# Second-chunk norms beside the first matmuls, inner weights in twelve blocks, outer squares and turns at later steps

**Trace summary.** One profiled execution on the slowest core, in us unless ns is written; L12 is line 12 of the kernel. 1 busy time (PEld: TensorE's weight loads), 2 busy tenths in 40 slices (PEclk: granted clock), 3 DMA queues, 4 the chain that ended last, 5 costly groups with the idle time before them and its releaser, 6 DMA issues.

```text
span 2213.1 us, 35216 instructions; the slowest of 8 cores (2204.3 to 2213.1 us)
## 1 busy us (share of the span) xinstructions
PE 1916.6 (87%) x13070; PEld 933.3 (42%) x13312; DVE 1014.0 (46%) x1859; ACT 860.3 (39%) x1419; POOL 843.4 (38%) x878
## 2 busy tenths in 40 slices
PE   2688888847789998999879999889998999879998
PEld 1344444423345554444334444345554444334443
DVE  1356666635588884222212212787884222223333
ACT  1366777635456663111111111456663111112211
POOL 3456666645777771111000003877771111001101
PEclk8899999978799999999889999999998999889999
DMA  9523333363110001673005550110001673016722
GB/s 189 139 66 80 78 77 77 77 124 74 35 45 12 21 19 30 105 114 64 15 10 77 78 86 13 29 42 12 20 18 29 106 115 63 15 30 132 156 66 95
DMA packets 177155, 145.62 MB, mean 66 GB/s; under 512 B 102188, under 2 KB 151852, under 8 KB 176992
## 3 DMA queue, kind: packets, MB, share of 16 engines
q0 software_dynamic: 63584, 88.56, 23.2%
q1 hardware_dynamic: 113408, 54.80, 9.8%
HBM read 167.40 MB, written 16.78 MB: 83 GB/s over the span
## 4 chain that ended last, share of the span: by engine, by line
PE 55%; DVE 17%; POOL 10%; DMA 8%; ACT 4%; issue 4%; SPq 2%; POOLq 0%; ACTq 0%; DVEq 0%
PE pX L988 7%; DVE cols L1276 4%; DMA h2B<-x_sb 4%; PE pJ L988 4%; PE pJ L760 4%; PE pJ L969 4%; PE pX L969 4%; PE pS L969 4%; PE tbf L969 4%; PE pJ L968 3%; PE tr L968 3%; PE pS L968 3%; PE pX L968 3%; PE pJ L898 3%; POOL cols L531 2%
## 5 line engine op out<-in xcount | busy, mean ns | idle before, releaser
L513 POOL DMA_DIRECT2D w1bf<-w1p x44 | 40.0, 910 | 530.9 <-PE tbf L969 503.0
L1104 ACT ACTIVATE i_pt<-pX 128x768 bf16<-128x768 f32 (+2 forms) x232 | 159.2, 686 | 196.5 <-PE pX L852 183.7
L1276 DVE TENSOR_REDUCE cols<-pS 128x2 f32<-128x768 f32 (+2 forms) x232 | 184.1, 794 | 77.3 <-PE pS L826 72.5
L988 PE MATMUL pX<-w2bf,geglu 128*128 128x512 bf16 (+1 forms) x861 | 198.5, 381 | 1.5 <-issue 0.6
L1403 DVE SCALAR_TENSOR_TENSOR geglu<-pX,b1a_sb,gelu 128x512 bf16<-128x512 f32 x88 | 62.0, 746 | 255.7 <-PE pX L969 255.7
L522 POOL TENSOR_SCALAR cols<-cols 128x1 f32<-128x1 f32 x96 | 18.2, 189 | 353.0 <-DVE cols L1328 171.9
L1168 ACT ACTIVATE gelu<-pS,b1g_sb 128x512 f32<-128x512 f32 (+1 forms) x88 | 55.7, 683 | 245.5 <-PE pS L969 245.5
L1168 ACT ACTIVATE gelu<-pJ,b1g_sb 128x512 f32<-128x512 f32 x88 | 55.7, 684 | 239.2 <-PE pJ L969 239.1
L988 PE MATMUL pJ<-w2bf,geglu 128*128 128x512 bf16 (+1 forms) x514 | 123.8, 392 | 25.6 <-DVE x_sb L1418 24.0
L969 PE MATMUL pJ<-ln2T,w1bf 128*128 128x512 bf16 x352 | 137.8, 391 | 0.8
L968 PE MATMUL pJ<-ln2T,w1bf 128*128 128x512 bf16 x336 | 132.0, 393 | 6.6 <-DVE ln2T L1371 4.3
(11 more groups left out here) (186 smaller groups left out, 4095.2 us busy)
## 6 DMA issues: line engine op xcount, KB each, us to landing
w1bf<-w1p POOLq DMA_DIRECT2D x40, 1024.0 KB, 9.9
w2bf<-w POOLq DMA_DIRECT2D x42, 256.0 KB, 10.3
x_scratch<-x_sb POOLq DMA_DIRECT2D x16, 512.0 KB, 3.3
x1b<-x_scratch SPq DMA_DIRECT2D x16, 512.0 KB, 4.8
h2B<-x_sb SPq DMA_DIRECT2D x32, 254.0 KB
out<-x_sb SPq DMA_DIRECT2D x15, 512.0 KB, 2.9
i_wqkv<-wqkv POOLq DMA_DIRECT2D x2, 3072.0 KB, 24.2
x_sb<-x POOLq DMA_DIRECT2D x1, 4096.0 KB, 76.4
```

Source lines behind the costliest of these rows:

```text
L513: pool.dma_start(bass.AP(FB[l].w1[n % 2], 0, [[4096, 128], [512, 8], [1, gw]]), bass.AP(dram[f"w1p{l}"].tensor, w1_off[grp * 4][0], [[2 * ...
L988: last = pe.matmul(ps[:, 0:512], B.gg[0:kw, (ii * NHT + kk) * 128:(ii * NHT + kk) * 128 + 128], B.w2[0:kw, kk * D + n * 512:kk * D + n * 5 ...
L1104: act.activation(bass.AP(IB[e // NT].pt[n % 3], 0, [[768, 128], [384, 2], [1, w]]), bass.AP(pX, 0, [[1024, 128], [512, 2], [1, w]]), AF.Ex ...
L1276: dve.tensor_reduce(i_mxp[e % 2][u % 2][:, u // 2 * 2:u // 2 * 2 + 2], bass.AP(pS, 0, [[1024, 128], [512, 2], [1, w]]), AX.X, ALU.max)._wa ...
```

**Starting point.**

| | before |
|---|---|
| time, median of 3 runs (lowest to highest) | 2309.22 us (2214.43 to 2398.76) |
| the profiled execution: time, span of its slowest core | 2214.67 us, 2213.1 us |
| TensorE matmul busy | 1916.6 us, 87% |
| VectorE, ScalarE, GpSimd busy | 46%, 39%, 38% |
| share of the chain that ended last | TensorE 55%, VectorE 17%, GpSimd 10%, DMA 8% |

**Task.**

```python
def attn(x):                                   # outer attention, 16 heads of 64, window 256, causal
    proj = lambda w, b: heads(x @ w.T + b)
    q, k, v = rmsnorm(proj(wq)), rmsnorm(proj(wk)), proj(wv)     # q, k clipped to +-1e4 first
    a = softmax(mask(q @ k.T / 8))
    return merge(a @ v) @ wo.T + wo_b
def layer(x, l):                               # inner layer, 8 heads of 64, window 512, two of them
    h = shift_token(x)                         # second half of the columns, moved by one token
    q, k, v = split(h @ wqkv[l])
    q, k = rotary_xpos(l2norm(q) * qs, l2norm(k) * ks)
    x = x + merge(local_attention(q, k, v)) @ wo[l]
    h = layernorm(shift_token(x)) * lg + lb
    a, g = split(h @ w1[l] + b1)               # hidden 2730
    return x + (a * gelu(g)) @ w2[l] + b2
x = x + layernorm(attn(layernorm(x)))
x = x + layernorm(layer(layer(layernorm(x), 0), 1))
```

**Change tried.**

- Outer attention: turns go from (step 0: k, 2: o, 5: norm, 7: q) to (1: q, 2: o, 3: k, 5: norm). The square, sums and root of q and k move by one, one and two steps. ScalarE's write of q and k waits for the root of the tile before.
- First inner layer: its weights come as 8 + 4 row blocks, one per step from step 5 of iteration NT-3, in place of two loads at step 0 of iteration NT-2. The second layer's come as twelve blocks too.
- Feed forward, first chunk: statistics, roots and normalisation of tiles 8 to 11, in pairs, and the statistics of 12 and 13, go among the 22 blocks of first matmuls; the turns of the two groups of four follow second matmuls (0,0), (0,1) and (4,1), (5,0) in place of (3,1), (4,0) and (6,1), (7,0).
- Start: small constants are loaded at once, the biases ahead of the weights, and VectorE waits for the constants only at its first turn's step.

```diff
-    TURNS = {0: ("kT", 1), 2: ("oT", -1), 5: ("lnT", 3), 7: ("qT", 2)}
+    TURNS = {1: ("qT", 1), 2: ("oT", -1), 3: ("kT", 1), 5: ("lnT", 3)}
...
# sync_program: ten small constants and first_rot(0) move from it == 1 to ahead of the loop
...
# pool_program
-        def load_inner(l):
-            load(IB[l].wqkv, f"wqkv{l}", D, 3 * INNER, D_wqkv)
-            load(IB[l].wo, f"wo{l}", INNER, D, D_woi)
+        def load_inner(l, k):
+            w, name, n, sig = (IB[l].wqkv, f"wqkv{l}", 3 * INNER, D_wqkv) if k < 8 else (IB[l].wo, f"wo{l}", D, D_woi)
+            k -= 8 * (k >= 8)
+            pool.dma_start(w[:, k * n:(k + 1) * n], dram[name][k * 128:(k + 1) * 128, :]).then_inc(sig, 16)
...
-            if p == 3 and ok(it + 2):
+            if p == 5 and ok(it + 2):
                 normal(0, it + 2)
...
-            if p == 5 and ok(it + 2):
+            if p == 7 and ok(it + 2):
                 normal(1, it + 2)
-            if (it, p) == (NT - 2, 0):
+            k = 8 * (it - NT + 3) + p - 5
+            if k == 0:
                 pool.wait_ge(oP_pj, pj_no["k", 1, NT - 1] + 1)
-                load_inner(0)
+            if 0 <= k < 12:
+                load_inner(0, k)
+        pool.dma_start(o_bias[:], dram["bias8"]).then_inc(D_wO[0], 16)
         for k, w in enumerate(("wqT", "wkT", "wvT", "woT")):
             load(wT[w], w, D, D, D_wO[k])
             if k == 0:
-                pool.dma_start(o_bias[:], dram["bias8"]).then_inc(D_wO[0], 16)
...
                 load_w1(l, 0, grp)
                 if grp < 10:
                     load_w2(l, 2 + 2 * grp, 4 + 2 * grp)
+                if grp in (3, 7):
+                    ln_root(l, 8 + (grp - 3) // 2)
+                    ln_root(l, 9 + (grp - 3) // 2)
             load_w1(l, 1, 0)
+            ln_root(l, 12)
+            ln_root(l, 13)
             load_w1(l, 1, 1)
-            for i in range(8, NT):
-                ln_root(l, i)
+            ln_root(l, 14)
+            ln_root(l, 15)
...
-                load_inner(1)
+                for k in range(12):
+                    load_inner(1, k)
# tensor_program, ffn: turns of the second chunk
-                    if tc == 0 and (ii, n) in ((3, 1), (4, 0)):
-                        turn_ln(2 * c + 2, 2 * (ii - 3))
-                        turn_ln(2 * c + 2, 2 * (ii - 3) + 1)
-                    if tc == 0 and (ii, n) in ((6, 1), (7, 0)):
-                        turn_ln(2 * c + 3, 2 * (ii - 6))
-                        turn_ln(2 * c + 3, 2 * (ii - 6) + 1)
+                    if tc == 0 and (ii, n) in ((0, 0), (0, 1)):
+                        turn_ln(2 * c + 2, 2 * n)
+                        turn_ln(2 * c + 2, 2 * n + 1)
+                    if tc == 0 and (ii, n) in ((4, 1), (5, 0)):
+                        turn_ln(2 * c + 3, 2 * (ii - 4))
+                        turn_ln(2 * c + 3, 2 * (ii - 4) + 1)
# scalar_program: out_of
+            if k in ("q", "k") and half == 0 and t:
+                act.wait_ge((oG_q, oG_k)[k == "k"], t)
# outer_step
-            if p == 2 and ok(it + 2):
+            if p == 3 and ok(it + 2):
                 square(0, it + 2)
             if p == 3 and ok(it + 3):
                 act.activation(o_lnx[:], xt(it + 3), AF.Identity, bias=o_lnm, scale=o_lrs)._wait_ge(
                     oG_ln, it + 4).then_inc(oA_ln, 1)
-            if p == 4 and ok(it + 2):
+            if p == 5 and ok(it + 2):
                 square(1, it + 2)
# ffn, after the two gelus of block ht
+                if tc == 0 and ht in (5, 6, 13, 14):
+                    ln_tile(l, {5: 8, 6: 9, 13: 10, 14: 11}[ht])
...
-                    for k in range(4):
-                        ln_tile(l, 4 * (G % 4) + k)
+                    if G % 4 == 3:
+                        for i in range(12, NT):
+                            ln_tile(l, i)
# vector_program: outer_step
+            if (it, p) == (-1, 1):
+                dve.wait_ge(D_const, 16 * NCONST)
+                own.mark(dve.tensor_scalar_mul(qn_eff, qn2[:], 0.125))
+                own.wait()
-            if p in (0, 7) and ok(it + TURNS[p][1]):
+            if p in (1, 3) and ok(it + TURNS[p][1]):
                 turned_out(TURNS[p][0], it + TURNS[p][1])
# sums(0) from step 3 to 4, sums(1) from step 5 to 6
# ffn, after the two products of block ht
+                if tc == 0 and ht in (2, 3, 9, 10, 17, 18):
+                    statistics({2: 8, 3: 9, 9: 10, 10: 11, 17: 12, 18: 13}[ht])
...
-            if tc == 0:
-                for i in range(8, 12):
-                    statistics(i)
             for ii in range(8):
                 residual(ii)
-                if tc == 0 and ii == 3:
+                if tc == 0 and ii == 0:
                     ln_evict(l, 2 * c + 2, 0)
-                if tc == 0 and ii == 4:
                     ln_evict(l, 2 * c + 2, 2)
-                    for i in range(12, NT):
-                        statistics(i)
-                if tc == 0 and ii == 6:
-                    ln_evict(l, 2 * c + 3, 0)
-            if tc == 0:
-                ln_evict(l, 2 * c + 3, 2)
+                if tc == 0 and ii in (1, 2):
+                    statistics(13 + ii)
+                if tc == 0 and ii in (4, 5):
+                    ln_evict(l, 2 * c + 3, 2 * (ii - 4))
```

More of the change, by code:

```diff
@@ L444, in turn_weights @@
                          transpose=True).then_inc(D_pt[m % 4], 16)
-        for it in range(-1, NT):
[L447 to L453, removed]
+        for t, n in ((m_low, "m_low"), (m_upi, "m_upi")):
+            sp.dma_start(t[:], dram[n]).then_inc(D_const2, 16)
+        for l in range(2):
+            for n, t in ((f"lng{l}", lng[l]), (f"lnb{l}", lnb[l]), (f"b1a{l}", b1a[l]), (f"b1g{l}", b1g[l])):
+                sp.dma_start(t[:], dram[n]).then_inc(D_const2, 16)
+        first_rot(0)
+        for it in range(-1, NT):
             for p in range(8):
@@ L882, in inner_project @@
                 if k == "k" and t == 0:
-                    pe.wait_ge(D_wqkv, 16 * (e // NT + 1))
+                    pe.wait_ge(D_wqkv, 128 * (e // NT + 1))
                     pe.wait_ge(iV_z, 2 * (e // NT) + 1)
                 if k == "o0" and t == 0:
-                    pe.wait_ge(D_woi, 16 * (e // NT + 1))
+                    pe.wait_ge(D_woi, 64 * (e // NT + 1))
                 if k == "o0":
@@ L1059, in outer_step @@
                 out_of(k, half, ii + d)
-            if p in TURNS and ok(it + TURNS[p][1]) and p not in (0, 7):
+            if p in (2, 5) and ok(it + TURNS[p][1]):
                 turned_out(TURNS[p][0], it + TURNS[p][1])
@@ L1252, in outer_step @@
                 stats(o_lst, o_lmv, xt(it + 3), it + 3, oV_ln, oG_ln)
-            if p == 3 and ok(it + 2):
+            if p == 4 and ok(it + 2):
                 sums(0, it + 2)
@@ L1257, in outer_step @@
                 stats(o_yst, o_ymv, xt(it - 2), it - 2, oV_y, oG_y)
-            if p == 5 and ok(it + 2):
+            if p == 6 and ok(it + 2):
                 sums(1, it + 2)
@@ L1395, in ffn, with statistics @@
             c, B = l * 2 + tc, FB[l]
+            def statistics(i):
+                ln_stats(l, i, 0)
+                ln_stats(l, i, 1)
             for ht in range(NHT):
@@ L1426, in residual @@
                             last_add(i - 1)
-            def statistics(i):
-                for n in range(2):
-                    ln_stats(l, i, n)
-            if tc == 0:
-                for i in range(8, 12):
-                    statistics(i)
             for ii in range(8):
                 residual(ii)
-                if tc == 0 and ii == 3:
+                if tc == 0 and ii == 0:
                     ln_evict(l, 2 * c + 2, 0)
-                if tc == 0 and ii == 4:
                     ln_evict(l, 2 * c + 2, 2)
-                    for i in range(12, NT):
-                        statistics(i)
-                if tc == 0 and ii == 6:
-                    ln_evict(l, 2 * c + 3, 0)
-            if tc == 0:
-                ln_evict(l, 2 * c + 3, 2)
-            elif l:
+                if tc == 0 and ii in (1, 2):
+                    statistics(13 + ii)
+                if tc == 0 and ii in (4, 5):
+                    ln_evict(l, 2 * c + 3, 2 * (ii - 4))
+            if l and tc:
                 last_add(NT - 1)
         dve.memset(c_eps, EPS)
-        dve.wait_ge(D_const, 16 * NCONST)
-        dve.tensor_scalar_mul(qn_eff, qn2[:], 0.125)
         for it in ITS:
```

**Estimate beforehand.** TensorE was taken to bound the path where the change acts, waiting for norms, transfers and exponents. From 2214.67 us, gains of 50 + 12 + 18 + 8 + 2 = 90 us gave 2125 us, range 2085 to 2175.

**Outcome.** New time over old: 0.9595, so faster.

The changed kernel takes 2128.59 us, median of 4 runs (2120.66 to 2183.07), beside 2262.34 us, median of 4, of the kernel before (2214.43 to 2398.76). Some executions of either kernel run several per cent long on the cores of one die or of both; the ratio leaves those out and is 0.9595, 95% interval 0.9575 to 0.9615. The profiled execution took 2122.66 us, 92 us less than the one of before. The sum forecast 90 us, but the parts are not those of the sum.

A forecast was written before the change was run, and what follows sets the result against it.

The forecast's parts named there:

- The sum: Whole kernel: feed forward 50 and clock 12, end of outer attention 18, outer steps 8, start 2, together 90 us.
- this 8 us: Outer steps: taking the square out of its clip's step frees ScalarE of a wait; gain counted as 8 us.
- the new step 3: Outer steps: step 3 then holds a square and a norm ahead of its exponent; set against the gain there.
- the 37.3 us of waits for exponents: Outer steps before: TensorE waits 37.3 us for exponents, 15 times; 8 us of gain counted.
- 62 us with its clock: Feed forward: 50 us from the holes of both layers, plus some 12 us of busy time from the clock.
- the waits of 13.6 and 12.1 us: Between feed-forward chunks: TensorE waits for the last normalised tile and a residual behind statistics of tiles 12 to 15; should go.
- forecast 2 us: Feed forward: turns after second matmul (0,1) wait for an eviction following that matmul's own residual, about 2 us lost.
- 18 us for the twelve blocks: End of outer attention: transposes slip between twelve blocks instead of one big load; 18 of 27.4 us waiting should go.
- 2 us from constants: Start: constants no longer gate the first norm, perhaps 2 us gained.
- The way to the other side: Outer steps: crowding delays exponents and turns 7 us per iteration, 112 us more, about 2265 us; over 2% slower: chance 0.04.

**Why the total was right and its parts were not.**

**The main cause is the outer steps' order.** Of the 92 us between the profiled executions, the outer squares, sums, roots and turns make 57 us: with these alone put back to their old steps the profiled execution took 2179.5 us instead of 2122.7 us, and one iteration of eight steps 27.4 us instead of 23.6 us. Before, an iteration was one round trip through four engines: clip of q (GpSimd, 1.05 us), square (ScalarE, 1.06), sums (VectorE, 1.4), root and scaling of q (GpSimd, 4.8), the clip of k queued behind that root, then ScalarE's square of k, 3.6 us late, with the exponent behind it. TensorE's turn of k stood early enough in the next iteration that the roots could not simply be put further back. The change loosens both ends, and both are needed: with the old order and only GpSimd's root of q moved behind the clip of k the kernel took 2178.5 us, with late turns and the old chain 2181.2 us, with the root behind the clip and only the turn of k late 2138.0 us. The later squares are a small part: with them alone put back the kernel took 2130.4 us, and the stretch from the first to the twelfth tile was 7 us longer. Which move gives the remaining 16 us of the 2138.0 was not separated further; the later squares and the later root of k are what is left.

**The forecast gave this 8 us.** I had the place right (exponents late behind ScalarE's squares) and mis-sized the term. The step that failed took the fix to be the square's place on ScalarE, saw that the new step 3 is crowded, and cut the 37.3 us of waits for exponents to 8 us. The crowding did not matter: in the changed kernel ScalarE is 77.2 us busy in 94 us and TensorE waits for no exponent. What mattered, GpSimd's root ahead of the second clip, is in the chain of the kernel before, line by line; the list of TensorE's waits, on which the term rested, names only the exponent at the end of it. Nor was the wait of TensorE a bound on the gain. The same four iterations took 111 us before (301 to 412 us, clock 0.95) and 94 us after (264 to 358 us, clock 1.00): 12 us of that were idle time of TensorE, and 5 us its slower clock. Between the divisions of the first and of the twelfth tile the time fell by 46 us, and the start and the end of the attention by 9 and 11 us more.

**The feed forward was forecast at 62 us with its clock, and gave 39 us.** What was forecast there happened: the waits of 13.6 and 12.1 us for the second chunk's norms went, a wait of 1.9 us for an eviction came (forecast 2 us), and the clock came back, so the second matmuls of the first chunk fell from 117.0 to 86.3 us in one layer and from 116.6 to 85.9 us in the other. Of these 31 us each, some 25 us are waits and 5 us are clock. The missed step is what runs in the new place. The norms bring their token shifts with them, and beside the first matmuls these meet the loads of first weights: on core 2 four blocks of each layer landed after 17 to 18 us in place of 10 us, TensorE waited 4 us for two of them, and behind such a wait it ran some 3 us at 0.51 of its clock. That took back 11 us in each layer. With each shift of 127 rows issued as 112 and 15 rows the blocks landed in 9.9 us, the waits were gone and those matmuls took 154 us again.

**The end of the outer attention was forecast at 18 us for the twelve blocks, and they gave the whole time nothing that shows.** The step that failed took the wait for one big load and held that small blocks would let the transposes slip between. With two large loads put back the kernel took 2116.0 us (2113.7 to 2140.2), with the blocks 2128.6 us (2120.7 to 2183.1). On one core the weighing waited 21.4 us in sum for transposes beside the large loads (once for 17.4 us), and 18.0 us in six shorter waits beside the blocks; on core 7, the slowest of the changed kernel, it was 20.2 us and 27.2 us. The same bytes still pass beside the same transposes. That stretch did become 11 us shorter, but the blocks are 3.5 us of it on the median core: it takes 108.7 us with them and 112.2 us with the two loads, and with the outer order put back and the blocks kept 116.1 us against the 119.6 us of before. On three cores it takes 116.5 to 119.6 us with the blocks, and 111 to 115 us on all eight with the two loads, so the slowest core, which sets the time, gains nothing. Why those three cores differ stays open.

**The start was forecast at 2 us from constants.** It became 9 us shorter, and 12.8 us longer again with the outer order alone put back, so no gain from the constants is seen.

**The way to the other side did not happen.** It assumed that three turns close together and a full step 3 delay every iteration by 7 us; in the changed kernel the chain of the middle iterations is TensorE alone.

So it is luck that 90 us forecast and 92 us measured agree: a missed 49 us in the outer steps stands against 23 us too much in the feed forward and 20 us too much at the end and the start. By these terms the gain would be 96 us, which the 92 us of the slowest core match within a few us. The total is no evidence for the sum.

**What to carry to other kernels.**

When a pipelined loop has a wait at the same place in every iteration, follow the chain once around the loop before sizing a fix: a slow operation that stands ahead of a short one in an in-order queue can be the bound although every engine has idle time, and loosening one end of such a round trip only moves the wait to the next engine unless the consumer moves too. When work moves into another stretch, list its transfers and not only its compute, and see what they meet there. Cutting a large load into pieces need not help its neighbours while the bytes and the place stay: here twelve blocks in place of two loads left the waits at 18.0 against 21.4 us on one core and made them longer on another, 27.2 against 20.2 us.

**What the runs showed of the hardware.**

A transfer of 127 rows of 2 KB from SBUF to SBUF runs through one DMA engine. DMA busy tenths and GB/s of the kernel after in 40 slices, core 2, 986 to 1002 us, where almost only shifts run:

```profile
DMA  2000000000000100000100000000000000000000
GB/s 41 0 0 0 0 0 0 0 10 10 20 15 5 20 0 26 26 26 26 31 26 26 26 26 26 26 26 26 26 26 26 26 26 26 26 26 26 26 26 26
```

It moves 26 GB/s, and the packets of its queue took 5.2% of the time of 16 engines in this stretch, less than one engine of them. At that rate 254 KB take some 10 us (an estimate from these rows), while 112 rows landed in 4.6 us beside a load. What I had not expected is its price for others: a 1024 KB load beside it landed after 17.4 us in place of 10. Between 863.0 and 865.5 us of the kernel after the core moved 16 to 31 GB/s with its engines at most a tenth busy, while the load issued at 850.0 us landed only 16.8 us later. I read this as the load's share on the shift's engine coming last; that the shift's shape is the cause is shown by the run with 112 and 15 rows, where the same load landed in 9.9 us.

The Trainium skill, on the page "DMA: Bandwidth & Descriptors", section "Why a DMA increments its semaphore by 16 and not by 1", says that the number of engines of a transfer is the largest one up to 16 that divides the outer dimension of both its sides, so that 127 partitions go to one engine. The trace agrees, with its 26 GB/s, and so does the split: 112 rows, 224 KB in 4.6 us, are faster than one engine at that rate.
